# A two-layer transformer on one core: the rank penalty moved from VectorE to ScalarE and GpSimd, one score tile for count and copy, and banks and arenas regrouped

## The chip, the cores and the metric

One core of one Trainium2 chip runs the whole program, in one launch. The metric is the device time of the core in microseconds, from the first to the last instruction with what lies around it. Engines: TensorE (PE; its weight loads are PEld), VectorE (DVE), ScalarE (ACT), GpSimd (POOL) and SyncE (SP, which issues all DMAs). TensorE's clock has two levels, 1.2 and 2.4 GHz; the profile gives the granted clock as a share of the upper one.

## What is computed

The input is 8 batches of 512 tokens by 128 features, in float32. Each goes through four residual blocks, each behind a layer norm: layer-0 attention, a small gated mixture, layer-1 attention in which every query keeps only its largest 51 scores, and a top-2 mixture of experts. The parts that matter here:

```python
# layer-0 attention: 16 heads, 8 + 32 dims per head, dense softmax over 512 keys
scores = einsum('bhqd,bhkd->bhqk', q * scale, k); attn = softmax(scores) @ v
# layer-1 attention: 8 heads of 16 dims, k = int(512 * 0.1) = 51
scores = einsum('bhqd,bhkd->bhqk', Q, K) * scale
thr    = top_k(scores, k)[0][..., k-1:k]            # the 51st largest of each row
probs  = softmax(where(scores >= thr, scores, -inf)); attn = probs @ V
# layer-1 experts: 8 experts, 128 slots each, hidden 688, all float32
hidden = gelu(x_e @ w0[e]) * (x_e @ w1[e]); y_e = hidden @ wo[e]; out = sum_e y_e @ combine_e
```

## The kernel before

Each engine runs a program of its own, and semaphores tie them together. The work of a batch is cut into five stages, written as Python generators that yield between steps: `proj` (load x, norm, projections of layer 0), `attend` (layer-0 attention), `after` (output projection, the gated mixture, the projections of layer 1; with `proj` this is called the front here), `mid` (layer-1 attention, router, dispatch) and `experts`. The loop over the 8 batches is unrolled and pipelined: in round n, `in_order` (L169) merges `proj` of batch n, `attend` of n or n-1, `after` of n-1, `mid` of n-2 and its rest of n-3, and `experts` of n-3. What stands behind what on an engine is written out by hand in the table `ORDER` (L60): in the string of an engine, "h1*3 m3 e3*2" means three steps of `attend` of batch n-1, one of `mid` of batch n-3, two of `experts` of batch n-3. An engine never departs from it; a step whose semaphore isn't there holds up all that is behind it.

`attend`: `attention_steps` (L114) gives 64 tiles of 128 queries by 512 keys for the row maxima (L763 on PE, `TENSOR_REDUCE` L1296 on DVE), which run ahead of 64 score tiles (L775), whose exponentials ScalarE takes (L1070) into a ring of 8 buffers and which PE weighs with v (L785). The operands `q0s` and `k0s` lie in `front_arena`; SP loads them from DRAM in two halves (L544, L547), 12 DMAs a batch. The PSUM banks are 0 to 2 for the tiles, 3 for the weighed sums, and 2 and 3 for the front.

`mid`, the first part (the rank): `rank_steps` (L150) lists 32 tiles (8 heads x 4 query tiles, 128 x 512 scores each). A first trial threshold per row comes from the standard deviation (`sdev`, L674). PE makes a score tile (L858), and ScalarE takes the Sign of score minus trial with a sum along the row (L1137, which is two instructions), which counts how many lie above. From these counts DVE makes a second trial (L1411 to L1413 and L1398). The second trial is counted over the 32 tiles again (another 32 PE tiles), and a third set of 32 tiles is copied to SBUF by ScalarE (L1147, `ranked`, 4 buffers). `rank_pair` on DVE treats two tiles at a time: the maximum of each row (L1426), the masking, by which all above the second trial becomes 0 (L1432), then the 16 largest of what is left: MAX8 (L1438), MATCH_REPLACE8 (L1442), MAX8 (L1446). From these and the counts the 51st largest is picked (L1472 to L1483). Rows for which that fails are redone by a loop under an `If`, which uses the tile `top8`.

`mid`, the second part: the thresholds are turned, split into three bfloat16 parts and written by DMA into rows of `q1s` ("edges", L1523 to L1536). Then come 32 tiles of probabilities: two PE tiles each (L922, L926), the exponential on ScalarE (L1157), the mask and product on DVE (L1545), in a ring of 8; and `weigh` (L936). After them stand the projections, the residual, the norm, the router with its softmax and its two choices, and 8 steps of building the combine matrices (L1629 to L1637 on DVE, L979 and L984 on PE, L1184 on ScalarE). `mid` uses banks 4 to 7.

`experts`: 16 units (two halves of 8 experts). A unit is 6 PE products with w0 and w1 (L1015, bank 0 and bank 1), a gelu (L1205) and a product on DVE (L1646); after each expert stands the down projection (L992) and a copy (L1195); at the end the sum over experts (L1030) and the residual (L1650). The weights stream through `STREAM` = 3 slots; SP loads an expert's four pieces when the expert three places earlier has ended.

## Time and profile before

| | before |
|---|---|
| median of 3 runs | 2363.93 us (2360.43 to 2365.91) |
| the profiled execution, its own time | 2365.86 us |
| its span | 2364.1 us |
| granted clock of TensorE, mean | 0.827 |
| busy: PE / DVE / ACT / POOL | 1754.3 / 1877.4 / 1222.6 / 115.8 us |

In the views below "busy" is the time in which an engine had at least one instruction under way; "mean ns" is the mean duration of one instruction, and as neighbours overlap a little, count times mean can be more than busy. Busy time of PE is modelled at its ends, so a share of 90% isn't a TensorE at its peak.

### The profile page before, as it was taken

To read this page: it belongs to the slowest core of one execution; us is meant where nothing else is said; L and a number is where in the kernel's file an instruction comes from. 1 tells how busy PE (TensorE), PEld (TensorE's weight loads), DVE (VectorE), ACT (ScalarE), POOL (GpSimd) and SP (SyncE) were. 2 spreads that over 40 slices of the span, in tenths; PEclk is the share of its full clock that TensorE was granted. 3 is DMA by queue.
4 is the path that set the end of the run, shared out by engine and by line. 5 is a ranking of instruction groups with operands and counts; after the bars stand their busy time and mean duration, and the time that the engine had idled before them with its cause. 6 is when DMAs were issued, how large, how long until landed. Compare 5 with 4: busy or idle time off the path is not lost. (4 is left out here: it accounts for less than half of the span.)

```text
span 2364.1 us, 27232 instructions
## 1 busy us (share of the span) xinstructions
PE 1754.3 (74%) x8288; PEld 826.3 (35%) x8288; DVE 1877.4 (79%) x4281; ACT 1222.6 (52%) x2609; POOL 115.8 (5%) x146
## 2 busy tenths in 40 slices
PE   2564774878778787878778787878778786767658
PEld 1121121122642246222642256223643255215327
DVE  1535799799887988799887989899987988598662
ACT  1240773467625674467625673467625673466222
POOL 0001000100010000100010000100000000000000
PEclk8695885888879897897878898988877887768779
DMA  5424114010652036110552046100642022202103
GB/s 105 79 50 72 18 33 75 13 20 1 150 111 28 1 106 136 28 20 1 150 111 28 1 110 149 22 9 9 171 77 28 1 72 92 27 1 90 60 0 95
DMA packets 145924, 138.77 MB, mean 59 GB/s; under 512 B 13207, under 2 KB 129255, under 8 KB 145767
## 3 DMA queue, kind: packets, MB, share of 16 engines
q1 hardware_dynamic: 145774, 136.99, 27.0%
q8 instruction: 68, 1.11, 0.2%
q14 instruction: 82, 0.67, 0.1%
HBM read 115.39 MB, written 21.04 MB: 58 GB/s over the span
## 5 line engine op out<-in xcount | busy, mean ns | idle before, releaser
L1296 DVE TENSOR_REDUCE mx<-PS 128x1 f32<-128x512 f32 x512 | 337.3, 682 | 109.8 <-PE PS L763 107.7
L858 PE MATMUL PS<-back_arena 96*128 96x512 bf16 x768 | 318.5, 451 | 141.8 <-ACT back_arena L1137 94.9
L1137 ACT ACTIVATE back_arena<-PS,ntrial 128x512 bf16<-128x512 f32 x512 | 350.6, 696 | 95.3 <-PE PS L858 53.4
L1070 ACT ACTIVATE front_arena<-PS 128x512 f32<-128x512 f32 x512 | 290.9, 616 | 142.3 <-PE PS L775 139.1
L763 PE MATMUL PS<-front_arena 120*128 120x512 f16 x512 | 232.7, 467 | 84.6 <-DMA front_arena<-parts 57.2
L1157 ACT ACTIVATE back_arena<-PS 128x512 f32<-128x512 f32 x256 | 149.1, 597 | 274.6 <-PE PS L922 273.7
L1015 PE MATMUL PS<-xeT,w 128*128 128x128 f32 x1536 | 226.0, 301 | 30.0 <-DVE late_arena L1646 22.8
L775 PE MATMUL PS<-front_arena 121*128 121x512 f16 x512 | 206.7, 429 | 42.5 <-DVE mx L1296 25.2
L1545 DVE SCALAR_TENSOR_TENSOR back_arena<-PS,back_arena 128x512 f32<-128x512 f32 x256 | 167.6, 687 | 84.2 <-ACT back_arena L1157 83.5
L1015 PEld LDWEIGHTS PS<-xeT,w 128*128 128x128 f32 x1536 | 210.2, 212 | 53.6 <-DVE late_arena L1646 25.9
L858 PEld LDWEIGHTS PS<-back_arena 96*128 96x128 bf16 x768 | 75.7, 104 | 380.7 <-ACT back_arena L1137 204.0
L1432 DVE SCALAR_TENSOR_TENSOR back_arena<-back_arena,trial 128x512 f32<-128x512 f32 x256 | 181.9, 743 | 0.0
L1147 ACT ACTIVATE back_arena<-PS 128x512 f32<-128x512 f32 x256 | 145.9, 609 | 63.0 <-issue 29.6
L1442 DVE MATCH_REPLACE8 back_arena<-back_arena 128x512 f32<-128x512 f32 x256 | 171.3, 675 | 0.0
L1438 DVE MAX8 back_arena<-back_arena 128x8 f32<-128x512 f32 x256 | 167.0, 682 | 0.0
L1446 DVE MAX8 back_arena<-back_arena 128x8 f32<-128x512 f32 x256 | 166.0, 681 | 0.0
L785 PE MATMUL PS<-front_arena,vaug 128*32 128x512 f32 x1024 | 160.7, 704 | 0.6
L1426 DVE TENSOR_REDUCE rowmax<-back_arena 128x2 f32<-128x1024 f32 x128 | 154.6, 1208 | 0.6
L992 PE MATMUL PS<-wo,late_arena 128*128 128x128 f32 (+1 forms) x768 | 126.3, 313 | 24.8 <-DVE late_arena L1646 24.8
L922 PE MATMUL PS<-back_arena 99*128 99x512 bf16 x256 | 110.0, 429 | 32.5 <-DVE back_arena L1545 16.8
L992 PEld LDWEIGHTS PS<-wo,late_arena 128*128 128x128 f32 (+1 forms) x768 | 113.0, 216 | 45.7 <-issue 32.8
L763 PEld LDWEIGHTS PS<-front_arena 120*128 120x128 f16 x512 | 52.6, 104 | 196.2 <-issue 93.8
(236 smaller groups left out, 2269.4 us busy)
## 6 DMA issues: line engine op xcount, KB each, us to landing
w<-in_L_ffn_w_kernel SPq DMA_DIRECT2D x128, 344.0 KB, 3.6
front_arena<-parts SPq DMA_DIRECT2D x48, 512.0 KB
wo<-in_L_ffn_wo_kernel SPq DMA_DIRECT2D x64, 320.0 KB, 4.1
parts<-front_arena SPq DMA_DIRECT2D x24, 768.0 KB, 5.3
back_arena<-parts SPq DMA_DIRECT2D x96, 128.0 KB, 6.3
front_arena<-parts SPq DMA_DIRECT2D x48, 128.0 KB
xin<-in_L_attn_x SPq DMA_DIRECT2D x8, 256.0 KB, 15.9
out<-xres SPq DMA_DIRECT2D x8, 256.0 KB, 3.6
```

Source lines behind the costliest of these rows:

```text
L763: pe.matmul(bank(to[0]), q0s[0:K0, h, qt * 128:(qt + 1) * 128], k0s[0:K0, h, :], start=True, stop=True).then_inc(tile_ready.sem, tile_read ...
L775: pe.matmul(bank(to[0]), k0s[0:K0 + 1, h, kt * 128:(kt + 1) * 128], q0s[0:K0 + 1, h, :], start=True, stop=True).then_inc(score0.sem, score ...
L858: return pe.matmul(bank(to), q1s[0:K1, h, qt * 128:(qt + 1) * 128], k1s[0:K1, h, :], start=True, stop=True)
L992: mm = pe.matmul(PS[:, 0, HALF:HALF + D], hid[0:n, e % 2, c, :], wo[0:n, (E1 * b + e) % STREAM, c, :], start=(c == 0), stop=(c == FC - 1))
L1015: mm = pe.matmul(PS[:, to, c * 128:(c + 1) * 128], weights[:, slot, cc:cc + 128], xeT[:, e * CAP:(e + 1) * CAP], start=True, stop=True)
L1070: act.activation(probs0[:, w % RING, :], bank(to[0]), ACT.Exp, scale=SCALE0).then_inc(prob0.sem, prob0.one())
L1137: act.activation(junk[:, n % 2, :], bank(4 + seen % 2), ACT.Sign, bias=ntrial[:, r, i:i + 1], accum_out=signs[:, r, i:i + 1]).then_inc(cou ...
L1296: dve.tensor_reduce(mx0[:, g:g + 1], bank(to[0]), AX.X, ALU.max).then_inc(tile_maxed.sem, tile_maxed.one())
L1432: dve.scalar_tensor_tensor(work[:, j % 2, :], ranked[:, j % 4, :], trial[:, 1, j:j + 1], ranked[:, j % 4, :], ALU.is_le, ALU.mult).then_in ...
L1438: used(j, dve.max(below[:, j, 0:8], work[:, j % 2, :]))
L1442: used(j, dve.match_replace(work[:, j % 2, :], below[:, j, 0:8], work[:, j % 2, :], -3.0e38))
L1545: dve.scalar_tensor_tensor(p, bank(4 + to[1]), 0.0, p, ALU.is_ge, ALU.mult).then_inc(prob1.sem, prob1.one())
```

## The change

The arithmetic of the rank: `FAR` is 2 to the 80th. The count and the copy of a tile now read the same PE tile, so that the third set of 32 PE tiles goes. ScalarE reads such a tile three times: the copy to `ranked`, a Relu of FAR * (score - second trial) into `far` (bfloat16, 4 buffers), and the Sign with FAR as its scale. GpSimd subtracts `far` from `ranked` into `work` (now 4 buffers, in a tensor of its own), which puts all scores above the trial far down. The masking on DVE (L1432) is gone. `rank_steps` lists only the first trial's counts, three to a pair of rank tiles.

Memory and banks: the front has `front_work` of its own instead of sharing `front_arena` with `q0s`, and uses bank 3 alone; layer-0 attention uses banks 0 and 1 for its tiles and 2 for the weighed sums; the experts use banks 6 and 7, which they share with `mid`. So the loads of `k0s` and `q0s` wait only for the scores of the batch before, while the probability tiles of `mid` now wait for the end of the `experts` before (`out_ready`). The expert weights have 2 slots instead of 3, and w0 and w1 are loaded apart from wo, each as soon as its own use has ended.

The order of all engines is written anew. In a full round the new DVE string has: 13 maxima of `attend` with the rest of `mid` of n-3 up to the router's choices; then the 16 rank pairs of `mid` n-2, with 25 maxima, the 8 combine steps and 4 steps of `proj` between the first of them, and the first 6 of the 16 expert products in the last two; then the pick of the threshold, 10 expert products, 11 steps of `after` and 16 maxima of the next batch; then the 32 probability tiles with 9 maxima. In the old one the 16 expert products and the steps of `after` stood among the rank pairs, and the 8 combine steps ahead of them. On PE the last combine step stands in front of rank pair 24, the first expert unit in front of pair 26, and units 1 to 15 and the sum behind pair 30.

```diff
-STREAM = 3
+STREAM = 2
+FAR = 2.0 ** 80
 ...
     "DVE": (
-        "p0 m3*2 h1*2 m3*2 h1*2 m3*2 h1 p0 m3*2 h1*2 m3*2 h1 m3*7 h1 m3*3 h1 m3*6 h1 m3*6 h1*3 m3 h1*2 m3 "
...
+        "p0 h1 m3 h1 p0 h1 m3 h1 m3 h1*2 m3 h1 m2*2 h1*2 p0 h1 m3 h1 m3*2 h1 m2 m3 p0 h1 m2 h1 m2*3 h1 m2 h1 "
...
     for i in range(0, TI, 2):
         out.append(("rank", 0, i))
-        out += rest[:per]
-        rest = rest[per:]
+        out += rest[:3]
+        rest = rest[3:]
...
+        front_work = sb("front_work", [128, 3904])
-        dense0 = front_arena[:, 8192:11264].bitcast(F16).rearrange("p (w i t) -> p w i t", w=2, t=S)
+        dense0 = front_work[:, 0:3072].bitcast(F16).rearrange("p (w i t) -> p w i t", w=2, t=S)
-        work = back_arena[:, 5120:6144].rearrange("p (w t) -> p w t", w=2)
+        work = ranks[:, 0:2048].rearrange("p (w t) -> p w t", w=4)
+        far = back_arena[:, 5120:6144].bitcast(BF16).rearrange("p (w t) -> p w t", w=4)
...
SP   sp.wait_ge(parts0_out.sem, parts0_out.at(b, 32))
+    if b:
+        sp.wait_ge(score0.sem, score0.at(b, 0))
     for dst, own, parts in ((k0s, 1, (0, 1, 0)), (q0s, 0, (0, 0, 1))):
-        if own == 0:
-            yield
-            if b:
-                sp.wait_ge(var_psum.sem, var_psum.at(b - 1, 1))
-                sp.wait_ge(parts1_out.sem, parts1_out.at(b - 1, 16))
...
POOL for j in (i, i + 1):
+        pool.wait_ge(rank_copied.sem, rank_copied.at(b, j + 1))
+        pool.wait_ge(far_ready.sem, far_ready.at(b, j + 1))
+        if j >= 4:
+            pool.wait_ge(rank_done.sem, rank_done.at(b, j - 3))
+        pool.tensor_tensor(work[:, j % 4, :], ranked[:, j % 4, :], far[:, j % 4, :], ALU.subtract
+                           ).then_inc(rank_masked.sem, rank_masked.one())
...
ACT  act.activation(ranked[:, j % 4, :], bank(4 + seen % 2), ACT.Identity
                    ).then_inc(rank_copied.sem, rank_copied.one())
+    act.activation(far[:, j % 4, :], bank(4 + seen % 2), ACT.Relu, scale=FAR,
+                   bias=ntrial[:, 1, j:j + 1]).then_inc(far_ready.sem, far_ready.one())
+    count(seen, 1, j)
...
PE   (mid, before the probability tiles)
     if b:
-        pe.wait_ge(combT_ready.sem, combT_ready.at(b, 0))
-        pe.wait_ge(xeT_ready.sem, xeT_ready.at(b, 0))
+        pe.wait_ge(out_ready.sem, out_ready.at(b, 0))
PE   (experts)
-    for weights, freed, ready, to in ((w0, gelu_ready, up_psum, 0), (w1, hid_ready, gate_up, 1)):
+    for weights, freed, ready, to in ((w0, gelu_ready, up_psum, 6), (w1, hid_ready, gate_up, 7)):
...
DVE  (rank_pair)
     for j in pair:
         yield
-        if j >= 2:
-            dve.wait_ge(rank_done.sem, rank_done.at(b, j - 1))
-        dve.scalar_tensor_tensor(work[:, j % 2, :], ranked[:, j % 4, :], trial[:, 1, j:j + 1],
-                                 ranked[:, j % 4, :], ALU.is_le, ALU.mult
-                                 ).then_inc(rank_masked.sem, rank_masked.one())
-    for j in pair:
-        yield
         dve.wait_ge(rank_masked.sem, rank_masked.at(b, j + 1))
-        used(j, dve.max(below[:, j, 0:8], work[:, j % 2, :]))
+        used(j, dve.max(below[:, j, 0:8], work[:, j % 4, :]))
```

## Rows read from the trace of the kernel before

**Rows 1.** The page: busy time of each engine

```profile
PE 1754.3 (74%) x8288; PEld 826.3 (35%) x8288; DVE 1877.4 (79%) x4281; ACT 1222.6 (52%) x2609; POOL 115.8 (5%) x146
```

**Rows 2.** Windows of L1545: from, to, length; busy (count), clock, DMA share, GB/s

```profile
427.00:691.00 264.00, 20.78 (x32) 0.86 0.31 65
...
1750.00:2009.00 259.00, 20.98 (x32) 0.84 0.18 44
2009.00:2226.00 217.00, 21.18 (x32) 0.77 0.20 48
2226.00:2361.00 135.00, 21.20 (x32) 0.87 0.13 40
```

**Rows 3.** Windows of all engines: from, to, length; PE, PEld, DVE, ACT, POOL busy

```profile
151.00:219.00 68.00, 23.76 (x97) 13.28 (x90) 24.46 (x75) 10.77 (x18) 10.40 (x8) 0.66 0.48 97
1486.00:1523.00 37.00, 32.82 (x141) 7.47 (x140) 29.54 (x58) 21.51 (x39) 1.01 (x1) 0.94 0.00 1
1523.00:1575.00 52.00, 42.86 (x201) 16.98 (x200) 43.27 (x137) 30.09 (x63) 2.67 (x5) 0.87 0.26 31
1575.00:1729.00 154.00, 120.47 (x613) 67.45 (x612) 142.91 (x300) 100.06 (x223) 4.99 (x7) 0.85 0.34 85
1729.00:1750.00 21.00, 16.51 (x83) 10.44 (x83) 16.66 (x41) 1.66 (x3) 5.43 (x1) 0.74 0.67 99
2090.00:2205.00 115.00, 79.24 (x372) 46.42 (x372) 106.69 (x203) 66.38 (x160) 0.00 (x0) 0.76 0.21 65
2290.00:2309.00 19.00, 14.86 (x48) 6.97 (x48) 15.87 (x32) 5.42 (x10) 0.00 (x0) 0.84 0.00 0
2309.00:2361.00 52.00, 46.35 (x352) 42.26 (x352) 9.22 (x17) 11.90 (x26) 0.00 (x0) 1.00 0.33 103
```

**Rows 4.** Groups of instructions by line, DVE, 1575 to 1729 us

```profile
L1432 DVE SCALAR_TENSOR_TENSOR back_arena<-back_arena,trial 128x512 f32<-128x512 f32 x32 | 22.8, 742 | 0.0
L1438 DVE MAX8 back_arena<-back_arena 128x8 f32<-128x512 f32 x32 | 20.9, 681 | 0.0
L1442 DVE MATCH_REPLACE8 back_arena<-back_arena 128x512 f32<-128x512 f32 x31 | 20.7, 675 | 0.0
...
L1426 DVE TENSOR_REDUCE rowmax<-back_arena 128x2 f32<-128x1024 f32 x16 | 19.3, 1208 | 0.1
L1296 DVE TENSOR_REDUCE mx<-PS 128x1 f32<-128x512 f32 x21 | 14.2, 678 | 0.1
L1646 DVE TENSOR_TENSOR late_arena<-PS,late_arena 128x384 f32<-128x384 f32 x16 | 8.8, 550 | 2.3 <-ACT late_arena L1205 1.9 <-PE PS L1015 0.3
...
L1256 DVE TENSOR_SCALAR xn<-xres,mv,rstd 128x128 f32<-128x128 f32 x8 | 2.2, 341 | 0.0
```

**Rows 5.** The same, ACT

```profile
L1137 ACT ACTIVATE back_arena<-PS,ntrial 128x512 bf16<-128x512 f32 x52 | 35.7, 699 | 8.8 <-PE PS L858 4.6 <-issue 3.9
L1070 ACT ACTIVATE front_arena<-PS 128x512 f32<-128x512 f32 x38 | 21.3, 634 | 6.7 <-PE PS L775 6.4
L1147 ACT ACTIVATE back_arena<-PS 128x512 f32<-128x512 f32 x30 | 17.0, 612 | 6.1 <-issue 4.2 <-DVE back_arena L1432 1.4 <-PE PS L858 0.3
L1137 ACT ACTIVATION_READ_ACCUMULATOR back_arena<-PS,ntrial 128x1 f32 x52 | 11.2, 215 | 0.0
```

**Rows 6.** Groups of POOL, whole span; then a timeline, 20 to 24 us

```profile
L666 POOL TENSOR_TENSOR xsum<-xres,xn 128x512 f32<-128x512 f32 x8 | 10.2, 1271 | 13.4 <-DVE xn L1256 13.4
...
21.50 1.69 POOL L657 TENSOR_TENSOR xsum<-xin,bo 128x128 f32<-128x128 f32 x4
21.57 1.71 DVE L1256 TENSOR_SCALAR xn<-xin,mv,rstd 128x128 f32<-128x128 f32 x4 [1.24 <-POOL rstd L646]
```

**Rows 7.** Waits of PE, 140 to 270 us; timeline of SP; DMA issues of the page

```profile
PE PS L763 <- DMA front_arena<-parts: 16.5, 1, 16.5
...
202.10 0.30 SPq L544 DMA_DIRECT2D front_arena<-parts  x1
...
w<-in_L_ffn_w_kernel SPq DMA_DIRECT2D x128, 344.0 KB, 3.6
```

More of the change, by code:

```diff
@@ L144, in attention_steps @@
         fill = fills.get(step[0], 0)
-        out[n] = (*step, [(filled + i) % 3 for i in range(fill)])
+        out[n] = (*step, [(filled + i) % (2 if maxima else 3) for i in range(fill)])
         filled += fill
@@ L150, in rank_steps, with counts @@
 def rank_steps():
[L153 to L161 removed]
+    def counts(g):
+        return [("count", 0, i) for i in range(g * GRP, (g + 1) * GRP)] + [("next", 0, g)]
+    out, rest = [("first", 0, 0)] + counts(0), []
+    for g in range(1, TI // GRP):
+        rest += counts(g)
     for i in range(0, TI, 2):
         out.append(("rank", 0, i))
[L164 to L165 removed]
+        out += rest[:3]
+        rest = rest[3:]
     return out
@@ L1445, in rank_pair @@
                         dve.wait_ge(dve_step.sem, last[j])
[L1446 removed]
+                        dve.max(below[:, j, 8:16], work[:, j % 4, :]).then_inc(rank_done.sem, rank_done.one())
                 yield
@@ L1454, in mid @@
                 for what, r, i in steps_rank:
-                    if what == "count":
-                        done += 1
+                    done += {"count": 1, "rank": 2}.get(what, 0)
                     if what == "first":
```

190 lines of the change are left out of this document (107 added, 83 removed), and 39 rows, old and new, of the table ORDER.

## The prediction

> **What bounds the kernel now.** The page comes first: DVE is busy 79% of the span and PE 74% [rows 1], so neither is the bound of the whole, and the question is which stage has which limit. `mid` of a batch can't begin its rank before `mid` of the batch before is nearly through (one set of `q1s`, `k1s` and of trial tiles), so the kernel is a chain of `mid` stages, one batch behind the other. The windows over L1545 count 32 probability tiles in each round and give the beat: 264 us for the first full round, 259 for the sixth, 1582 us for six, or 263.7 each; then 217 for the last rank round and 135 for the end [rows 2]. Ahead of them lie 427 us of start.
>
> The windows of one round give its four parts [rows 3]: the probabilities 37 us (1486 to 1523), the tail with router and combine steps 52, the rank 154, the gap in which the threshold is picked 21. In the rank DVE is busy 142.91 of 154 us, 93%, the highest share that I found: this part is DVE's. ACT has 100.06 there. The last batch shows the intrinsic sizes with little beside them: 8 combine steps take 19 us, and the experts alone 52 us, in which PE is busy 46.35 at full clock (1.00).
>
> **The change, part by part.** The sum is made against the profiled execution, 2365.9 us, of which the span is 2364.1; the median of the runs is 2363.9, 0.1% less.
>
> *Masking.* 32 maskings take 22.8 us of DVE a round [rows 4], and they go. On POOL 32 subtractions come in; the nearest row is the addition of 128x512 at 1.27 us [rows 6], so a pair takes 2.5 us, against a pair on DVE without masking of 1.21 + 2 x (0.68 + 0.68 + 0.68) = 5.3 us, the second MAX8 taken like the first [rows 4]. POOL keeps up by a factor of two and hides behind DVE; with four `work` buffers it is a pair ahead. If it took over twice as long it would be the bound. Queued behind it on POOL are the small powers for the front's norms, which are needed only after the last pair.
>
> *ScalarE.* In the rank it now has 56 counts at (35.7 + 11.2) / 52 = 0.90 us, 50.5; 32 copies at 17.0 / 30 = 0.57, 18.1; 32 Relus, which no row shows, between a copy's 0.57 and a Sign's 0.69, taken as a copy since input and path are the same, 18.1; 44 exponentials at 21.3 / 38 = 0.56, 24.7 [rows 5]; and some 13 for copies of combine tiles, the projections, the averages and the first gelu. Sum 124.5 us, where it had 100.
>
> *VectorE in the rank.* 142.9 of before, less 22.8 for masking, less 11 of the 16 expert products (8.8 x 11/16 = 6.1), less the steps of `after` that now stand behind (about 16: front work of both kinds took 24.46 us of DVE between 151 and 219, where nothing else ran [rows 3]), plus the 8 combine steps, 15.9 [rows 3], plus 4 more maxima, 2.7 [rows 4], less two steps of `proj`, 1.5: 115 us. At 93% that is 124 us. But ACT has 124.5 us of its own and must hand over its last tile one to two pairs before DVE ends; at 93% it takes 134 us, and DVE ends some 4 us later. So **the rank is taken as 138 us, and ScalarE sets it**; 130 if both pack without gaps, 146 if they wait on each other.
>
> *TensorE.* 32 tiles of about 0.4 us go, 13 us of PE a round. They hide behind DVE today, so they are worth nothing by themselves.
>
> *Tail.* The 19 us of combine steps leave it: 52 - 19 = 33 us. Before the first rank pair still stand the loads of the next `q1s` and `k1s` and the first 8 counts, which keep it from being shorter.
>
> *Gap.* Here lies the cost. The experts now share banks 6 and 7 with `mid`, so they come after the last combine step and must end before the probabilities. By the new order, 6 of 16 units lie beside the last rank pairs and 10 units with the sum in the gap. Alone the experts take 52 us; at (52 - 9 for the sum) / 16 = 2.7 us a unit, 36 us are left. To these come on PE the float32 products of `after` (about 12 of the 23.76 us between 151 and 219) and 17 maximum tiles at 0.4, together 19, of which the experts' own bubbles (52 - 46.35) hide a little: 36 + 16 = **52 us where 21 stood**. DVE has some 40 us there and is no longer the bound. The low end is 46 (more hidden), the high end 62 (waits of the front's chain on top).
>
> *Probabilities.* 37 us, with or without maxima beside them (DVE is busy 29.54); unchanged.
>
> A round: 37 + 33 + 138 + 52 = 260 instead of 263.7, so 6 x -3.7 = -22 us.
>
> *Start.* PE stood 16.5 us for the second half of layer 0's operands, whose DMAs went out at 202.1 us and had landed at 218.6 [rows 7]. They waited for the front of batch 0, which used the same arena. In the new kernel both halves, 33 us at that speed, may start when the scores of batch 0 are done, at about 150 us: attention of batch 1 begins at 183 instead of 219, beside `after` of batch 0. The loads of `mid` follow in SP's queue behind a row of maxima that is there by then. -36 us, with 20 and 45 as ends.
>
> *Last rank round.* 217 us: of its rank of 115 us with 106.69 busy [rows 3] the masking leaves, the combine steps come in, 11 products go: (106.7 - 22.8 + 15.9 - 6.1) / 0.93 = 101; gap 38, since the front is empty; tail 29, probabilities 37: 205, so -12.
>
> *Two slots.* Two pieces of 344 KB land in 3.6 us each [rows 7] and an expert lasts 5.3 us, so the load for the expert after next fits just about; 3 us are added for the end, 0 and 10 as bounds. In the gap, other work lengthens an expert, and nothing is added.
>
> Sum: 2365.9 - 36 - 22 - 12 + 3 = **2299 us**.
>
> **The rivals.** *Both engines pack* (a rank of 130, a gap of 48): a round of 248, 6 x -15.7 = -94, the last round -17: 2365.9 - 94 - 36 - 17 + 3 = 2222 us. For it speaks that before DVE was held at 93% through a mixed stage; against, that ACT was never busy over two thirds of the rank [rows 3] and would now have to be at over 90%.
>
> *The experts stand bare in the gap* (slower). If the first six units find no place beside the rank, because the last combine tile comes late on ACT and every unit waits for its product on a full DVE, the gap is 52 + 19 = 71 us: 19 more in seven rounds, 2299 + 133 = 2432 us. It decides from a gap of 52 + 67 / 7 = 62 us on. For it: PE's order holds unit 1 until the last rank tile. Against: PE runs two pairs ahead of DVE by the four `ranked` buffers.
>
> *GpSimd takes a port from VectorE.* At 21.5 us four additions of POOL and four TENSOR_SCALARs of DVE ran together, and DVE's four took 1.71 us [rows 6], where eight of them took 2.2 us in the rank [rows 4], so half as much each. Whether MAX8 and its like are slowed no row shows; in the rank POOL has only 5 us. The 32 DVE instructions of the combine steps now stand among the subtractions, which fill 48% of the time; each could wait half of 1.27 us: 32 x 0.48 x 0.64 = 10 us a round, in seven rounds 70: 2369 us, no change. The Trainium skill ("SBUF — State Buffer", "Who interferes with whom") has it so: a VectorE instruction in a 2-port mode or with two SBUF inputs shares a lock with a GpSimd instruction that reads SBUF, and the second one waits for all of the first; a reduction never does. By that rule the moved work stays cheap for the maxima, and only the combine steps pay.
>
> *The change doesn't do what it says.* If the new mask or count failed in some rows, tiles would go through the redo loop; one tile is 13 instructions of 0.68 us, 9 us of DVE. 20 such tiles would be 180 us: 2480. Nothing speaks for it.
>
> **How the numbers follow.** Forecast (2240 to 2355) 0.55; packed 0.18; bare experts 0.18; port 0.07; redo 0.02. The range takes in the packed case and part of the bare one: 2205 to 2400. A difference of 0.2%, 5 us, is about what a measurement of this kernel can tell from none. Faster by over 0.2%: 0.55 and 0.18 less a little for the upper edge, 0.72; within it 0.06, from the port case; slower 0.22.
>
> **What would show it.** Right: the windows over L1545's successor give rounds near 260, with a start of about 390; in the rank ACT is busy over 85% and DVE under 90%; the second half of layer 0's operands goes out before 155 us; a gap near 52 us with PE over 85% busy. POOL shows 256 subtractions of about 1.3 us and nobody waits for them long. Wrong: a gap over 62; a rank over 146 with ACT idle; combine TENSOR_SCALARs far over 0.54 us; rounds below 250, if ScalarE's load costs nothing.

## The result, and the profile after

The changed kernel takes 2348.5 us in the median, beside 2361.4 us for the kernel before on the same chip: a ratio of 0.9949, with a 95% interval of 0.9937 to 0.9961. It is faster by 0.5%, where 2.7% was forecast. The profiled execution took 2347.8 us, with a span of 2346.1. These are the page's row of busy times, and the windows of VectorE's pass over the probability tiles (now line 1577), which answer to [rows 1] and [rows 2]; columns as there:

```profile
PE 1682.2 (72%) x8032; PEld 781.5 (33%) x8032; DVE 1764.2 (75%) x4025; ACT 1316.9 (56%) x2853; POOL 410.2 (17%) x402
```

```profile
435.00:694.00 259.00, 21.27 (x32) 0.89 0.30 64
1742.00:1990.00 248.00, 21.38 (x33) 0.86 0.18 46
1990.00:2208.00 218.00, 20.65 (x32) 0.74 0.20 51
...
435.00:1990.00 1555.00, 128.45 (x193) 0.88 0.29 62
```

The six rounds take 1555 us, 259.2 each: forecast 260. But they begin at 435 us, where the kernel before began at 427 and the forecast had 391. The last rank round takes 218 us, forecast 205, and the end, from 2208 us to the end of the span, 138, as it did before (2226 to 2364). So the start gives +8 us, the rounds -27 and the last rank round +1. That is -18 us, the distance of the two profiled executions (2347.8 and 2365.9). The six rounds aren't alike: the first five take 259, 259, 262, 263 and 263 us, the sixth 248.

The windows of the fifth round, and as the last line the rank of the last round, answer to [rows 3]:

```profile
1479.00:1514.00 35.00, 30.86 (x148) 7.98 (x148) 27.61 (x47) 22.29 (x41) 0.00 (x0) 1.00 0.13 40
1514.00:1549.00 35.00, 24.61 (x139) 9.30 (x132) 24.64 (x96) 21.25 (x48) 11.39 (x9) 0.93 0.41 46
1549.00:1692.00 143.00, 98.29 (x398) 40.40 (x397) 128.13 (x258) 104.96 (x241) 35.70 (x31) 0.80 0.30 52
1692.00:1742.00 50.00, 45.61 (x328) 37.93 (x328) 38.43 (x105) 15.62 (x30) 3.95 (x6) 1.00 0.45 138
2055.00:2167.00 112.00, 61.40 (x204) 28.26 (x201) 107.76 (x211) 79.66 (x188) 35.13 (x31) 0.63 0.05 16
```

Probabilities 35, tail 35, rank 143, gap 50: the shape of the forecast (37, 33, 138, 52). In the rank, though, it is DVE that is busy for 128 of 143 us (90%). ACT has 105 (73%), and VectorE never waits for it there. ScalarE's rows in that rank, answering to [rows 5]:

```profile
L1153 ACT ACTIVATE back_arena<-PS,ntrial 128x512 bf16<-128x512 f32 x54 | 38.8, 722 | 1.2 <-issue 1.2
L1092 ACT ACTIVATE front_arena<-PS 128x512 f32<-128x512 f32 x44 | 26.6, 624 | 8.8 <-PE PS L793 8.8
L1182 ACT ACTIVATE back_arena<-PS,ntrial 128x512 bf16<-128x512 f32 x30 | 21.9, 732 | 0.0
L1180 ACT ACTIVATE back_arena<-PS 128x512 f32<-128x512 f32 x30 | 19.0, 633 | 2.1 <-DVE rowmax L1466 2.1
```

The Relu is 0.73 us, not the 0.57 taken. With the read-out of the sums (13.1 us) these groups make 119 us, yet the window has 105 busy: the groups overlap, so sums over groups give too much, and the forecast's 124 us was such a sum. GpSimd's 256 subtractions took 1.16 us each, a little under the 1.27 us of [rows 6].

VectorE's longest waits of the six rounds (line waited at, what for, us in total, times, longest):

```profile
DVE late_arena L1678 <- PE PS L1033: 82.3, 37, 10.9
DVE mx L1334 <- PE PS L781: 53.0, 45, 4.9
```

The first is nearly all new (the same wait was 4.1 us before): line 1678 multiplies an expert's two halves, and VectorE stands 82.3 / 6 = 14 us a round for TensorE's product, once for about 10 us. TensorE's own longest waits between 1549 and 1692 us say what it did meanwhile:

```profile
PE PS L878 <- ACT back_arena L1153: 15.3, 17, 3.1
PE PS L781 <- DMA front_arena<-parts: 8.7, 1, 8.7
```

In TensorE's written order the first row maxima of the next attention stand between expert units 3 and 4, and their operands came late. Over the six rounds:

```profile
PE PS L781 <- DMA front_arena<-parts: 40.3, 5, 9.1
```

These are one wait of 6.4 to 9.1 us in each of the first five rounds. The sixth has no operands to load and no such wait, and there VectorE stands 7 us at the product, where it is 13 to 16 us in the other five.

### The profile page after: what moved, and what is told of

The parts are those of the page before. It is cut to its first block and busy times, and to the rows that moved or that the text cites. A ratio compares the mean times of both kernels' runs of the same rounds, so it can differ in the third digit from the quotient of the medians.

```text
span 2346.1 us, 27070 instructions
## 1 busy us (share of the span) xinstructions
PE 1682.2 (72%) x8032; PEld 781.5 (33%) x8032; DVE 1764.2 (75%) x4025; ACT 1316.9 (56%) x2853; POOL 410.2 (17%) x402
## 5 line engine op out<-in xcount | busy, mean ns | idle before, releaser
L704 POOL TENSOR_TENSOR ranks<-back_arena 128x512 f32<-128x512 f32 x256 | 294.7, 1160 | 770.5 <-ACT back_arena L1182 396.9
L1153 ACT ACTIVATE back_arena<-PS,ntrial 128x512 bf16<-128x512 f32 x512 | 364.4, 716 | 38.9 <-issue 34.7
L878 PE MATMUL PS<-back_arena 96*128 96x512 bf16 x512 | 231.6, 478 | 172.9 <-ACT back_arena L1153 150.4
L793 PE MATMUL PS<-front_arena 121*128 121x512 f16 x512 | 223.2, 442 | 62.3 <-ACT front_arena L1092 44.2
L1182 ACT ACTIVATE back_arena<-PS,ntrial 128x512 bf16<-128x512 f32 x256 | 185.5, 725 | 0.0
L657 POOL TENSOR_TENSOR rstd<-veps,mhalf 128x4 f32<-128x4 f32 x32 | 32.5, 1016 | 835.1 <-DVE veps L1286 835.1
L1475 DVE MATCH_REPLACE8 ranks<-back_arena,ranks 128x512 f32<-128x512 f32 x256 | 171.6, 676 | 0.0
L1678 DVE TENSOR_TENSOR late_arena<-PS,late_arena 128x384 f32<-128x384 f32 x128 | 70.8, 553 | 133.8 <-PE PS L1033 130.0
L878 PEld LDWEIGHTS PS<-back_arena 96*128 96x128 bf16 x512 | 52.0, 104 | 357.1 <-ACT back_arena L1153 286.5
L1479 DVE MAX8 back_arena<-ranks 128x8 f32<-128x512 f32 x256 | 166.0, 681 | 0.0
L1471 DVE MAX8 back_arena<-ranks 128x8 f32<-128x512 f32 x256 | 165.6, 681 | 0.0
L1241 ACT ACTIVATE late_arena<-PS 128x384 f32<-128x384 f32 x128 | 63.1, 493 | 175.0 <-PE PS L1033 174.4
```

What stands on the lines that cost most here:

```text
L704: pool.tensor_tensor(work[:, j % 4, :], ranked[:, j % 4, :], far[:, j % 4, :], ALU.subtract).then_inc(rank_masked.sem, rank_masked.one())
L793: pe.matmul(bank(to[0]), k0s[0:K0 + 1, h, kt * 128:(kt + 1) * 128], q0s[0:K0 + 1, h, :], start=True, stop=True).then_inc(score0.sem, score ...
L878: return pe.matmul(bank(to), q1s[0:K1, h, qt * 128:(qt + 1) * 128], k1s[0:K1, h, :], start=True, stop=True)
L1153: act.activation(junk[:, n % 2, :], bank(4 + at % 2), ACT.Sign, scale=(1.0, FAR)[r], bias=ntrial[:, r, i:i + 1], accum_out=signs[:, r, i:i ...
L1182: act.activation(far[:, j % 4, :], bank(4 + seen % 2), ACT.Relu, scale=FAR, bias=ntrial[:, 1, j:j + 1]).then_inc(far_ready.sem, far_ready. ...
L1471: used(j, dve.max(below[:, j, 0:8], work[:, j % 4, :]))
```

## The experiments

Ratios are to the kernel before on the same chip. "Rounds from" is the start of VectorE's first pass over the probabilities, "a round" the mean of the six rounds, both in the profiled execution. Each edit shown is the difference to the kernel that it names, cut to its core.

| run | us | ratio (95%) | rounds from | a round |
|---|---|---|---|---|
| before, after (profiled) | 2361.4, 2348.5 | 0.9949 (0.9937 to 0.9961) | 427, 435 | 263.7, 259.2 |
| late_scores | 2347.5 | 0.9939 (0.992 to 0.9959) | 433 | 257.1 |
| two_tiles | 2392.3 | 1.0121 (1.0085 to 1.0156) | 459 | 262.3 |
| one_bank | 2434.0 | 1.0314 (1.0278 to 1.035) | 464 | 268.5 |
| mask_off | 2438.8 | 1.0325 (1.029 to 1.0361) | 441 | 274.6 |
| one_tile | 2436.8 | 1.0319 (1.0289 to 1.0348) | 444 | 272.0 |
| mask_and_tile | 2519.5 | 1.0681 (1.0653 to 1.0709) | 454 | 285.3 |
| start_banks | 2307.7 | 0.9786 (0.9752 to 0.9821) | 396 | 258.4 |
| start_order | 2334.2 | 0.9902 (0.9871 to 0.9932) | 427 | 258.0 |
| start_both | 2300.1 | 0.9756 (0.9735 to 0.9777) | 398 | 257.2 |
| start_both_late | 2306.8 | 0.9796 (0.9772 to 0.982) | 397 | 257.4 |
| dve_mask | 2408.4 | 1.0229 (1.0203 to 1.0255) | 442 | 264.6 |
| pool_twice | 2420.0 | 1.0262 (1.0236 to 1.0288) | 434 | 269.4 |
| weights_first_1 | 2381.5 | 1.0091 (1.0055 to 1.0127) | 403 | 270.5 |
| weights_first_3 | 2385.4 | 1.0096 (1.006 to 1.0132) | 402 | 272.2 |
| extra_bytes | 2303.3 | 0.9754 (0.9719 to 0.9789) | 391 | 257.6 |

### The start: banks

two_tiles and one_bank take the kernel before and give it one part of the new bank plan each.

```diff
-                for what, g, kt, i, to in steps0:
+                for what, g, kt, i, to in (steps0 if b else steps00):
```

(steps00 is the same list of steps with two banks for the tiles, used for batch 0 alone.)

> The kernel before with one edit: the first attention of batch 0 has two banks for its score tiles and not three; all later rounds are as before. Theory A (the start of the changed kernel is late because each exp has only one tile ahead of it): the stretch from the first maximum to the last exp of batch 0 grows from 75 us by 15 to 25 us, and the time of 2361 us by the same, to 2376 to 2386 us. Theory B (the attention is bound by the matmuls of the projections and maxima between, and the other 25 us of the changed kernel come from the interleaved projections of batch 1): the stretch grows by under 5 us and the time is that of before within 0.2%.

```diff
-                    if i >= 2:
-                        pe.wait_ge(lo0.sem, lo0.at(b, i - 1))
-                    pe.matmul(bank(2 + i % 2), w, xnT[2][:], start=True, stop=True).then_inc(proj0.sem, proj0.one())
+                    if i >= 1:
+                        pe.wait_ge(lo0.sem, lo0.at(b, i))
+                    pe.matmul(bank(3), w, xnT[2][:], start=True, stop=True).then_inc(proj0.sem, proj0.one())
```

> The kernel before with one edit: the layer-0 projections of every batch use one bank in turn and not two. Theory A (the projection becomes a chain TensorE, ScalarE, VectorE of 3.7 us each, as in the changed kernel): in batch 0 the first row maximum comes at 87 us instead of 76 (+11 us). In later rounds, where these steps lie among the experts, the chain costs nothing or a few us each: 2361 + 11 = 2372 us, with up to 5 us a round 2405 us. Theory B (projections have slack in batch 0 also): within 0.2% of before.

two_tiles: the stretch from first maximum to last exp grew from 75 us (76 to 151) to 105 us (77 to 182), the rounds began 32 us later, and the time rose by 30. Theory A holds, with a price above its range. (The granted clock in the stretch was 0.73 where it had been 0.88; but the changed kernel, too, takes 100 us for it, 88 to 188, at 0.95.) one_bank: the first maximum came at 87 us, as expected. But the rounds began at 464, 37 us late: behind the first attention the front of batch 0, beside which projections of batch 1 stand, took 15 us longer, and the stretch from the first rank pair to the first probabilities 12. Each round was 4.8 us longer. The chain is dearer than either theory said, in the old order at least; no run here shows where in the round the 4.8 us go.

start_banks does the reverse in the changed kernel:

```diff
+    steps00 = attention_steps(H0, True, (0, 1, 6))
...
-                    pe.matmul(bank(3), w, xnT[2][:], start=True, stop=True).then_inc(proj0.sem, proj0.one())
+                    pe.matmul(bank(3 if b else 2 + i % 2), w, xnT[2][:], start=True, stop=True
+                              ).then_inc(proj0.sem, proj0.one())
```

> The changed kernel with its first batch alone given back the banks that stand free there: the projections of batch 0 use two banks in turn, and its attention three banks for score tiles (the third is the bank of the experts, who have no work yet). All later rounds are untouched. Theory A (the 44 us by which the start came later than forecast are the price of these banks): two_tiles cost the kernel before 30 us and the first maximum came 11 us later in one_bank, so the first probabilities of layer 1 begin at about 395 us instead of 435, and the time is 2348 - 41 = 2307 us. Theory B (the start is held by the load of the next operands and by the written order of the front behind the next maxima): the attention of batch 0 gets shorter, the rest waits, and under 15 us is gained, 2335 us or more.

2307.7 us, with the rounds from 396: Theory A to a microsecond. The first attention runs from 75 to 151 us, as in the kernel before; of the 37 us by which it ends earlier than in the changed kernel, 14 are gained in the projections and 23 in the tiles. The order of SyncE's loads shows it too; this row is from its timeline in the changed kernel (start us, us, what):

```profile
187.37 0.34 SPq L550 DMA_DIRECT2D front_arena<-parts  x1
```

and this is the same row in start_banks:

```profile
150.27 0.34 SPq L551 DMA_DIRECT2D front_arena<-parts  x1
```

Both issue the operands of batch 1 as soon as the scores of batch 0 are through, as the change promises, and in both TensorE then stands some 19 us for them. The scores are through 37 us earlier once they have banks. The operands themselves needed 28 us to the first maximum (187 to 215, and 150 to 179), where the forecast took 33.

start_order changes the written order of the first round alone: what stands behind the last step of batch 0's attention is sorted so that the steps of batch 1's attention come last.

```diff
+    return before + [t for t in behind if t[0] != "h0"] + [t for t in behind if t[0] == "h0"]
```

> The changed kernel with one edit of the order in the first round alone: the front of batch 0 stands ahead of the attention of batch 1 on all engines, where it stood between its first 25 maxima. Theory A (the front waits behind maxima that wait for operands until 215 us): the front ends 20 to 25 us earlier, at about 233 instead of 256 us, and the rank of batch 0 begins earlier by as much; the maxima of batch 1 are pushed back by 15 us, which the rank covers: 2348 - 20 = 2328 us. Theory B (the attention of batch 1 is on the path of the start just as much, as the first stretch of rank is filled by it): within 0.4% of the changed kernel, 2339 to 2358 us.

Its front ends at 227 us where it ended at 256. The first rank pair comes only 6 us earlier (275 after 281), since counts stand behind the attention's maxima; the rounds begin 8 us earlier, and the time falls by 14 us (2334.2 after 2348.5; by the ratios, on the same chips, 11). That is between the two theories.

> The edits of start_banks and start_order together: the first batch has two banks for its projections and three for its score tiles, and in the first round the front of batch 0 stands ahead of the attention of batch 1. start_banks alone took 2308 us, with the front of batch 0 done at 220 us although it stands between maxima (the operands of batch 1 landed at 178 us, before the front needed the engines); start_order alone took 2334 us, 14 less than the changed kernel. Theory A (the two are worth their sum): 2294 us. Theory B (with the attention done early the front waits for nothing, so its order is worth nothing more, or costs since it now delays the attention of batch 1): 2303 to 2316 us.

2300.1 us, between the two theories. With the banks the order brings at most the 8 us beside start_banks, and the intervals of the two ratios overlap. The traces show no gain in the start: the front ends at 198 us where it ended at 220, but the first rank pair comes at 247 after 245 and the rounds begin at 398 after 396. This version and extra_bytes below are the fastest found, 2.4% under the kernel before (0.9735 to 0.9777).

### The round: what the mask's move is worth

mask_off moves the mask in the kernel before, whose banks, arenas and loads stay. (GpSimd's subtractions get places in its order, `work` gets four buffers, and one step of the second trial stands a step earlier on VectorE.) one_tile leaves the second count's own score tile out of it; mask_and_tile does both.

```diff
-                        dve.scalar_tensor_tensor(work[:, j % 2, :], ranked[:, j % 4, :], trial[:, 1, j:j + 1],
-                                                 ranked[:, j % 4, :], ALU.is_le, ALU.mult
-                                                 ).then_inc(rank_masked.sem, rank_masked.one())
+                            act.activation(far[:, j % 4, :], bank(4 + seen % 2), ACT.Relu, scale=FAR,
+                                           bias=ntrial[:, 1, j:j + 1]).then_inc(far_ready.sem, far_ready.one())
...
+                            pool.tensor_tensor(work[:, j % 4, :], ranked[:, j % 4, :], far[:, j % 4, :], ALU.subtract
+                                               ).then_inc(rank_masked.sem, rank_masked.one())
```

> The kernel before with the mask alone moved: a Relu on ScalarE and a subtraction on GpSimd in place of the VectorE pass over every rank tile; the second count still has tiles of its own, and banks, the front's arena, the loads and the order of the front and the experts stay as before (the combine steps of one VectorE step stand behind the next trial, GpSimd's subtractions have places in its order). Theory A (the mask pass of VectorE, 32 of 1.2 us in a round, is what the rank stage gives up, and the rest of the change is only needed to make use of it): the rank stage goes from 154 to about 140 us, with DVE's share near 85%, and the time by 14 us in each of six rounds and the last rank round, 2361 - 98 = 2263 us. Theory B (the rank stage of before is also held by TensorE and its tiles or by ScalarE, which now gets 32 more operations of 0.73 us): under 5 us a round, 2330 us or more. Theory C: ScalarE's 23 us more a round lengthen the stage by more than VectorE's pass frees, and the time goes above 2361 us.

```diff
-                    if what == "count":
+                    if what == "count" and r == 0:
...
+                            count(seen, 1, j)
```

(The first pair of lines is TensorE's and ScalarE's, the last line ScalarE's, behind its copy of the rank's tile. The step of the second trial is moved here too.)

> The kernel before with the score tile of the second count left out: ScalarE's Sign of the second trial reads the tile that the copy reads, TensorE makes 32 score tiles fewer in a round; the mask stays on VectorE. Theory A (TensorE's work in the rank counts): 32 of 0.42 to 0.48 us, 14 us in a round, is TensorE's, and VectorE, busy 90%, sets the stage: no more than 2 us a round, 2348 to 2362 us. Theory B (a tile held for 1.4 us instead of 0.6 makes TensorE wait in its written order, before any gain): 3 to 8 us a round more, 2385 to 2425 us.

> The kernel before with both halves of the change in the rank: mask by ScalarE and GpSimd, and one tile for copy, penalty and second count; banks, arenas, loads and the written order stay as before (but for the two moves that mask_off had). mask_off alone took 2439 us with rounds of 275 us: its score tiles are held for 1.3 us by copy and Relu, and TensorE stood 112 us at them. Theory A (the new arithmetic is a loss in the old order, since TensorE, which also carries the experts and the next attention there, stands at a tile of two that is held for 2.1 us): 2420 us or more, and the whole gain of the change is its order with the banks. Theory B (without the 32 extra tiles ScalarE's release comes in time): the rounds are 258 us or less, 2320 us or less. Between the two, the rest of the change brings the difference to 2348 us.

All three are slower, by 76, 79 and 161 us. For mask_off the sign was right under Theory C alone, but not its reason: ACT is busy 115 of 155 us in that rank, and the rank is no longer than the 154 us of before. For one_tile the sign and the wait of Theory B hold, with a price just above its range (8.3 us a round, 2436.8 us), and for mask_and_tile Theory A. TensorE's group for the score tiles, in mask_off's rank (1363 to 1518 us):

```profile
L872 PE MATMUL PS<-back_arena 96*128 96x512 bf16 x82 | 33.3, 443 | 24.8 <-ACT back_arena L1165 14.0 <-ACT back_arena L1151 10.8
```

and in that of mask_and_tile (1406 to 1573 us):

```profile
L872 PE MATMUL PS<-back_arena 96*128 96x512 bf16 x50 | 21.1, 468 | 21.0 <-ACT back_arena L1141 20.7
```

TensorE stands 21 to 25 us a rank because ScalarE hasn't given a score tile back, where the whole round of before had 15 us. Over the six rounds this wait is 12 us a round longer than before in mask_off (165.3 us after 92.8), 3 in one_tile (110.8) and 8 in mask_and_tile (138.0). VectorE is busy 15 us a round less in mask_off ((1383.6 - 1292.0) / 6) and idle 26 more; its wait for TensorE's tiles at the next attention's row maxima went from 21.2 to 93.5 us, 12 a round, and to 64.2 and 137.9 us in the other two. This fits a price that is paid in the time that a tile is held, which TensorE hands on in its one order to the attention and to VectorE, and not in ScalarE's busy time. That it is the whole of the price is not shown: in mask_and_tile the rounds grew by 22 us and TensorE's wait for tiles by 8.

dve_mask is the changed kernel with the mask back on VectorE.

```diff
-                            act.activation(far[:, j % 4, :], bank(4 + seen % 2), ACT.Relu, scale=FAR,
-                                           bias=ntrial[:, 1, j:j + 1]).then_inc(far_ready.sem, far_ready.one())
...
+                            dve.scalar_tensor_tensor(work[:, m % 4, :], ranked[:, m % 4, :], trial[:, 1, m:m + 1],
+                                                     ranked[:, m % 4, :], ALU.is_le, ALU.mult
+                                                     ).then_inc(rank_masked.sem, rank_masked.one())
```

> The changed kernel with the mask given back to VectorE: no Relu on ScalarE and no subtraction on GpSimd, one VectorE pass over each rank tile as before; banks, arenas, loads, the written order and the single tile for copy and count stay. VectorE was busy 128 of 143 us of the rank stage and has 32 passes of 0.74 us more: 128 + 24 = 152 us, less about 5 us of lengthening beside GpSimd. Theory A (VectorE sets the rank in the new order): the stage goes from 143 to about 160 us, and with six rounds and the last rank round the time to 2348 + 7 x 17 = 2467 us, so that the new arithmetic brings all of the difference and more. Theory B (the rank is set by ScalarE's releases of the tiles, which get 0.73 us faster): under 5 us a round, 2383 us or less.

2408.4 us, between the two theories, and 60 more than the changed kernel. So the mask's move is needed for it to win: without it, banks and order are 2.3% slower than the kernel before, and without them the mask's move is 3.3% slower. But it is worth 5.5 us a round and not 17, and 13 us in the last rank round (232 us after 218). The windows over the six rounds show where the rest went (columns as in [rows 3]), for the changed kernel:

```profile
435.00:1990.00 1555.00, 1189.15 (x5969) 569.23 (x5969) 1297.44 (x2980) 978.48 (x2132) 303.14 (x271) 0.88 0.29 62
```

and for dve_mask:

```profile
441.00:2030.00 1589.00, 1218.93 (x5965) 577.56 (x5970) 1385.22 (x3174) 880.09 (x1942) 81.72 (x79) 0.85 0.27 61
```

The mask passes of dve_mask are 134.9 us of VectorE, 22.5 a round; but VectorE is busy only (1385.2 - 1297.4) / 6 = 14.6 us a round less without them, for its other operations are longer beside GpSimd. And among its waits in dve_mask stands the one at the experts' product:

```profile
DVE late_arena L1676 <- PE PS L1027: 26.9, 24, 3.6
```

It is 26.9 us there and 82.3 in the changed kernel, 9.2 us a round more. 14.6 - 9.2 = 5.4 us, beside 5.5 measured. So over half of the freed time is idle time now.

The rounds one by one say where. From the first to the sixth the mask's move brings 11, 6, 5, 1, 0 and 10 us. In the fifth, where it brings nothing, dve_mask has these windows of the rank and the gap:

```profile
1578.00:1733.00 155.00, 108.55 (x458) 47.30 (x459) 151.79 (x312) 91.88 (x216) 2.29 (x2) 0.79 0.27 57
1733.00:1772.00 39.00, 36.52 (x267) 30.56 (x266) 30.31 (x84) 12.50 (x23) 2.69 (x5) 1.00 0.43 135
```

Its VectorE is busy for 98% of a rank of 155 us. The changed kernel's rank is 12 us shorter, but its gap is 11 us longer (50 after 39): TensorE gets through 60 matmuls less beside the rank (398 after 458) and has 61 more in the gap (328 after 267), where it is busy over 90% in both. In dve_mask TensorE waits 3.5 us for the operands in all six rounds, and 40.3 in the changed kernel. In the sixth round no operands are loaded; there the wait at the product is nearly the same in both (7.3 and 6.3 us), and 10 us of the mask's time are gained.

### Beside GpSimd

```diff
+                            pool.tensor_tensor(work[:, j % 4, :], ranked[:, j % 4, :], far[:, j % 4, :], ALU.subtract
+                                               ).then_inc(sub_once.sem, sub_once.one())
+                            pool.wait_ge(sub_once.sem, sub_once.count)
```

> The changed kernel with every subtraction of GpSimd done twice, one after the other, to the same tile: 64 of 1.16 us in a round beside VectorE, and each mask is ready 1.2 us later. Theory A (GpSimd's passes slow VectorE's elementwise operations through the memory they share, about 5 us a round, and the lengthening doubles): the combine steps of line 1665 go from 0.80 to about 0.90 us in the mean, and the time rises by 7 x 5 = 35 us to 2383 us. Theory B (only the first maximum over each masked tile waits, VectorE's operations stay as long): those means stay, VectorE waits for masks where it waited for none, and the time is up to 2360 us. The rest is the same in both: the maxima and replacements keep 681 and 675 ns.

A round grew by 10.3 us, the last rank round by 12 and the time by 71, and VectorE's busy time by (1365.4 - 1297.4) / 6 = 11.3 us a round. It waits for no mask among its longest waits, so this is Theory A, with twice the price that it named. Groups of VectorE over the six rounds, in dve_mask, which has no subtractions (a combine addition, a combine step over iotas, the first step of a second trial):

```profile
L1663 DVE TENSOR_TENSOR back_arena<-back_arena 128x512 f32<-128x512 f32 x48 | 33.2, 692 | 1.6
...
L1659 DVE TENSOR_SCALAR back_arena<-iotas,rs 128x512 f32<-128x512 f32 x48 | 25.8, 538 | 0.4
...
L1443 DVE TENSOR_SCALAR tmp<-signs 128x8 f32<-128x8 f32 x24 | 3.7, 156 | 0.0
```

The same groups in the changed kernel, and a MAX8:

```profile
L1471 DVE MAX8 back_arena<-ranks 128x8 f32<-128x512 f32 x192 | 124.3, 681 | 0.0
...
L1665 DVE TENSOR_TENSOR back_arena<-back_arena 128x512 f32<-128x512 f32 x48 | 38.2, 796 | 1.6
L1661 DVE TENSOR_SCALAR back_arena<-iotas,rs 128x512 f32<-128x512 f32 x48 | 30.1, 627 | 0.4
...
L1451 DVE TENSOR_SCALAR tmp<-signs 128x8 f32<-128x8 f32 x24 | 12.1, 503 | 0.0
```

And in pool_twice, with twice the subtractions:

```profile
L1475 DVE MAX8 back_arena<-ranks 128x8 f32<-128x512 f32 x192 | 124.1, 679 | 0.0
...
L1669 DVE TENSOR_TENSOR back_arena<-back_arena 128x512 f32<-128x512 f32 x48 | 43.2, 900 | 1.6
...
L1665 DVE TENSOR_SCALAR back_arena<-iotas,rs 128x512 f32<-128x512 f32 x48 | 34.7, 722 | 0.4
```

A combine addition takes 692, 796 and 900 ns in the mean; a step over 8 columns takes 156 ns alone and 503 beside the subtractions, so it waits rather than works. MAX8 keeps 679 to 682 ns throughout. The means hide two kinds of instruction; least, median and longest of the combine addition in the changed kernel:

```profile
L1665 DVE TENSOR_TENSOR back_arena<-back_arena x64: 691/693/1524, 535.9 to 2288.5; 128x512 f32<-128x512 f32 x64
```

Of these 64, 56 aren't lengthened, and 8 are, by 0.83 us each: the first of them begins 0.20 us after a subtraction has begun and ends 0.55 us after it has ended. Summed over all of VectorE's groups but the mask, the changed kernel pays about 6.5 us a round. That agrees with the rule of the Trainium skill ("SBUF — State Buffer", "Who interferes with whom") that the prediction cites: a reduction is never held up, and a VectorE instruction in a 2-port mode or with two SBUF inputs waits for the end of the GpSimd instruction that came first.

### The stand at the operands

late_scores is the changed kernel with the first steps of the next attention behind more expert units, on TensorE (shown) and on VectorE:

```diff
-        "h1*2 m2*3 h1*2 m2 h1*2 m2 h1*2 m3 h1*8 m2 h1*3 e3*2 m2*2 p0 h1 m2 h1*2 e3 f1 e3*2 f1 e3 h0*3 e3*6 m2 "
-        "e3 f1 h0*4 e3 f1 h0 e3*2 m2 h0 e3 h0 m2 e3 f1 h0 e3*2 h0 e3 h0*2 f1 e3 h0 f1 h0 e3 f1 e3 h0 f1 e3 f1 "
+        "h1*2 m2*3 h1*2 m2 h1*2 m2 h1*2 m3 h1*8 m2 h1*3 e3*2 m2*2 p0 h1 m2 h1*2 e3 f1 e3*2 f1 e3*7 m2 "
+        "e3 f1 h0*7 e3 f1 h0 e3*2 m2 h0 e3 h0 m2 e3 f1 h0 e3*2 h0 e3 h0*2 f1 e3 h0 f1 h0 e3 f1 e3 h0 f1 e3 f1 "
```

> The changed kernel with one edit: in TensorE's written order the first seven steps of the next attention stand behind expert unit 8 and no longer between units 3 and 8, and on VectorE its first four maxima stand behind hid of unit 7. Theory A (the wait for the operands costs the whole round): the 8.7 us in a round that TensorE stands at the first row maximum of the next attention, waiting for the operands to be loaded, and with it most of VectorE's 10.3 us of wait for the expert products, go. Seven rounds of 8: 2349 - 55 = 2293 us, at the least 2325 us. Theory B (the wait covers something else, as VectorE is 90% busy in the rank anyway and the experts have slack): the wait row goes, and the time stays within 0.4%, 2339 to 2358 us. If the attention's steps were wanted early for the gap, the gap (50 us) grows and the time rises.

2347.5 us in the median of 14 runs, no change: Theory B. (The profiled one, 2331.6 us, is the fastest of the 14, so its rounds in the table flatter it.) VectorE's wait at the product fell only from 82.3 to 70.2 us, and TensorE's waits of the six rounds show why; these are late_scores' rows, where the wait for operands is gone:

```profile
PE PS L781 <- DVE mx L1334: 48.1, 80, 2.0
PE PS L1033 <- DMA w<-in_L_ffn_w_kernel: 37.9, 5, 10.3
```

It waits for the experts' weights instead, which go out behind the operands.

> start_both and late_scores together. late_scores alone was the changed kernel's time (2347.5 us): the 40 us that TensorE stood at the next attention in five stretches went, and 38 us of standing at the experts' weights came, since the transfers of the operands and of the weights share the queues for 32 us in a round, 99% busy. Theory A (the load is the limit, whatever the order makes wait for it): within 0.3% of start_both. Theory B (the late order pays once the start is not in its way): 10 us or more below start_both.

2306.8 us, against 2300.1: no gain here either, Theory A.

Three more edits asked whether the bytes or their place in SyncE's queue cost the time. weights_first_1 and weights_first_3 are start_both_late with another order of SyncE's loads, extra_bytes is start_both with more transfers.

```diff
-        "f2 h1*3 p0*3 e3*13 m2 h0 e3*4 p0 f1"
+        "f2 h1*3 p0*2 e3*1 p0 e3*12 m2 h0 e3*4 p0 f1"
```

(weights_first_3 has e3*3 and e3*10.)

> start_both_late with one edit of the written order of the loads: the first weights that the experts wait for (w of the third expert) stand ahead of the next attention's operands and not behind them. In start_both_late TensorE stood 35.3 us in five stretches at the weights of an expert, about 6 us a round, and the operands of 3.8 MB went out just before them. Theory A (the place in the queue is the limit): the wait at the weights goes, the operands come some 16 us later, when the late order wants them (first maximum at 1658 us, operands landed at about 1640), so 6 us a round come back: 2307 - 36 = 2271 us. Theory B (the bytes are the limit, the same waits come back at another instruction): 2297 to 2316 us.

> The same with three loads ahead of the operands: w and wo of the third expert and w of the fourth. These are issued only when the second expert's products are done, so the operands come about 10 us later than in weights_first_1. Theory A: the maxima of the next attention now wait for operands, 5 us a round more than in weights_first_1. Theory B: the same as start_both_late within 0.4%.

```diff
+                for n in range(3):
+                    sp.dma_start(spare_dram[n], parts0_dram[n % 2, 2:].rearrange("i (h j) t -> j (i h) t", j=DR)
+                                 ).then_inc(spare_out.sem, spare_out.dma())
```

> start_both with three more transfers of 512 KB each in a round, behind the next attention's operands and ahead of the experts' weights, from one place of the memory outside to another; nothing reads them. At 170 GB/s, as the transfers of 1650 to 1684 us ran, they take 9 us. Theory A (VectorE's idle 9 us in the rank, at the product of an expert, is the price of this burst of transfers, and each further us of it costs a us of the round): the wait at line 1686's products grows by 9 us a round and the time by 50 to 70 us, to 2350 to 2370 us. Theory B (the wait covers other work of TensorE, and the rounds have slack for it): under 3 us a round, 2320 us or less.

Neither weights_first kernel follows its theories: both are some 75 us slower than start_both_late, 13 and 15 us a round. SyncE stands at the first weights until TensorE has done with their slot (27.5 us in one round), and the operands behind it go out later: in that round 191 us after the first probabilities, where start_both_late has 171. TensorE then stood 117.0 us in the rounds of weights_first_1 at the weights (35.3 in start_both_late), which come behind the operands again from the second load on. extra_bytes cost nothing that can be told (2303.3 after 2300.1, with ratios of 0.9754 and 0.9756; a round 257.6 after 257.2), though the extra transfers stood in the queue: one expert's weights came 4 us later (TensorE waited 4.5 us for them where it had waited 0.4), and this was caught up within the experts. So Theory B holds. VectorE's stand isn't the price of the bytes: 1.5 MB more behind the operands don't lengthen it (75.1 us after 72.3).

## Why the prediction was right and wrong

The sign and the shape of a round held. The size was off by 44 us in the start and 13 in the last rank round; the rounds gave 5 us more than forecast, and the end cost nothing where 3 us were taken. That makes the 49 us between 2299 and the profiled 2347.8.

**The start is the step that failed**: "In the new kernel both halves, 33 us at that speed, may start when the scores of batch 0 are done, at about 150 us: attention of batch 1 begins at 183 instead of 219". The loads do start at once when the scores are done; but 150 us was read from the kernel before, whose first attention had three banks for its tiles and its projections two. The same change took a bank from each. The scores were through at 187 us, the attention of batch 1 began at 215, and the term of -36 us measured +8. start_banks shows the cause by giving both back: the start is 39 us shorter, and the time 2307.7 us. Against the kernel before it then gains 31 us in the start, and the last 5 of the 36 stay open. The bank plan was among the changes described and stood in no term of the sum.

**The last rank round** (-12 forecast, +1 measured) was mis-sized in its rank, 112 us and not 101. VectorE was busy 107.8 us where the sum had 93.7. Beside the subtractions the combine addition takes 900 ns there and a TENSOR_SCALAR of the combine 733, and two steps of the second trial 771 and 611; against their means in dve_mask these four groups make 6.4 of the 14 us. The rest was not told apart. VectorE was busy for 96% of the window and not 93%.

**The rounds** came out at 259.2 for 260, and part of that nearness is luck. "ScalarE sets it" was wrong: it was busy 73% of the rank, not over 85%, with 105 us where the sum had 124.5; VectorE was busy 128 us where the sum had 115, 90% of the rank. The two errors nearly cancelled, and the rank was 143 for 138 and the gap 50 for 52. The mean also holds a sixth round of 248 us beside five of about 261. Masking left VectorE as said, but the sum has no term for what came in its place. The price of the port rival, 10 us a round, was put in none of the other cases, and 6.5 us of it did come (11.3 more with the subtractions doubled). And VectorE's stand at the expert's product, 9 us a round more than with the mask on VectorE, stood nowhere. The bare-experts rival (gap from 62 us) did not come: PE was busy 91% of a gap of 50.

**The end** is 138 us on both sides when both are read to the end of the span: two slots for the experts' weights cost nothing there, where 3 us were taken. That 32 score tiles fewer on TensorE are worth nothing was not tested alone in the new order; in the old one, leaving them out made the rounds 8 us longer.

What stays open: how to win back the 9 us a round that VectorE stands at an expert's product once the mask is gone. The stand goes with the stretch in which the operands travel: with the mask on VectorE the rank is long enough to cover it, and the sixth round, which loads none, doesn't have it. But late_scores moved TensorE's wait without gain, an earlier place for the weights lost, and more bytes behind the operands changed nothing. Operands that arrive sooner were not tried, nor any other order that gives these 9 us back.

## What to carry to other kernels

When a change moves work to other banks, price each pair of engines that loses a bank from the stretch where nothing else runs, here the first batch: two banks for three cost it 30 us, and giving idle banks back to that batch alone brought 41 us where the whole change had brought 13. For a second operation on the tile that TensorE must refill, count how long the tile is held, and what stands behind it in the written order: mask and single tile together were 161 us slower in the old order, while in the new one the mask's move brings 60. When the busiest engine of a stage is relieved, look for the transfer that its work had covered. And of work moved from VectorE to GpSimd count the other VectorE operations beside it, down to the smallest ones.

## What the hardware showed unexpectedly

A VectorE step over 8 columns went from 156 to 503 ns in the mean beside GpSimd's 1.16 us subtractions, while MAX8 and MATCH_REPLACE8 over 512 columns kept 681 and 676 ns. In the stretch in which start_both's queues carried the operands they were busy over 90% in all slices of 2.25 us but one, at 96 to 219 GB/s. In extra_bytes, where 1.5 MB more stood behind the operands, two slices at over 90% carried 284 and 316 GB/s, and a round took no longer. So a full busy share was not the limit of the rate.
